# Expert stage of a fused four-layer kernel: GpSimd sends a pair's answers two pairs later, between the second and the third of its four products

## The chip, the cores and the metric

One core of one Trainium2 chip runs the whole program as one launch. The metric is the device time in microseconds (us). The kernel before took 1860.36 us, the median of two runs (1860.02 and 1860.7).

## The reference

Four sublayers follow each other, each `x = layernorm(x + f(x))`, all in fp32 on x of 4 x 1024 x 256: gated linear attention with decay, a mixture of experts, attention that keeps the 32 largest scores of each row, and a feed-forward layer with weights and inputs rounded to FP4. The change lies in the second one:

```python
E, H, I, TOP_K = 8, 256, 1024, 2
probs = softmax(x @ gate_w.T)                 # 4096 tokens, 8 experts
w, idx = top_k(probs, TOP_K); w = w / w.sum(-1)
combine = zeros((T, E)).at[arange(T)[:, None], idx].add(w)
def step(acc, inputs):                        # over the 8 experts
    gup, dn, ce = inputs                      # 2I x H, H x I, T
    g, u = split(x @ gup.T, 2, axis=-1)
    acc = acc + ce[:, None] * (silu(g) * u @ dn.T)
```

The fourth sublayer rounds its three weight matrices to FP4 in blocks of 16. That rounding needs nothing from the layers before it, and this kernel does it inside the expert stage.

## The kernel before, in words

The tokens are sorted by expert into slots of 128 in the DRAM tensor `dispatch`. The expert stage (`stage_experts`) works on 30 **pairs** (`NBLK = 30`), blocks of 256 slots (`TB = 2` tiles of 128) that share one expert's weights, and then on 8 single tiles. All matrix products are split in two parts each: a value is cut to a coarse part (`_hi`, a cast on ScalarE) and a rest (`_lo`, a subtraction), and three products replace one. There is no scheduler: each engine runs the instructions of its own function in the order written, and semaphores hold them together.

In each pair:

- **TensorE** does four up groups (`up`: `NG = 4` groups, each 12 matmuls for gate_ps and 12 for up_ps), four transposes for the next pair (`turn`), then the down products (`down`, 48 matmuls on y_ps). gate_ps and up_ps have two buffers each, so group 2 waits for what VectorE made of group 0: its gate products for `silu`, its up products for `h_lo`.
- **ScalarE** does the tanh of each group (L1626), the cut of h (L1593), the cut of the next pair's up weights `up_hi`, four pieces (L1580), the cut of x (L1587), at the pair's end the two copies y_ps to `y_out` (L1640), and then the next pair's `down_hi` (L1598). `y_out` has one buffer, so the first copy of pair i waits until the answers of pair i-1 have landed: `act.wait_ge(stored, i * TB * 16)`.
- **VectorE** does silu (L1712), the product with up_ps (L1717), the rest `h_lo` (L1665) for each group, then `x_lo` (L1659). Behind them stands one third of the FP4 rounding of a piece of a weight matrix (`round_fp4`, nine steps in three **thirds**, so the thirds take turns from pair to pair). The thirds are: first L1685, L1687, L1689; **second** L1691, L1694, L1697; **last** L1699, L1701, L1703. Pieces of the gate and up matrices are 88 x 512 and fill pairs 0 to 23; those of the down matrix are 128 x 352, from pair 24 on.
- **GpSimd** does, for pair i: the ids (L1787), four rests `up_lo` (L1773, "products" in the words of the title; each needs ScalarE's `up_hi` of the same piece), the two indirect DMAs that write the answers of a pair from `y_out` to `by_token` (`hand_back`, L1793, which waits for `y_free`, ScalarE's copies), and the rest `down_lo` (L1780, which needs `down_hi`). It works one pair ahead of TensorE.
- **SyncE** loads the weights: each half of `up_raw` after two of the `up_lo` are done, `down_raw` after `down_lo`.

Of the kernel before, what the change touches and what calls it, by code (L numbers as in the profile page):

```python
# [38 lines left out]
NBLK = (NSUB - NS) // 2  # L39
# [1283 lines left out]
def stage_experts(nc, g, block):  # L1323
# [5 lines left out]
    with ExitStack() as ctx:  # L1329
# [11 lines left out]
        NG = NMF // G  # L1341
# [426 lines left out]
        @block.gpsimd  # L1768
        def _(pool):
            def rest_up(i, n):  # L1770
                pool.wait_ge(up_hi_done, i * NG + n + 1)
                tiles = slice(n * G, (n + 1) * G)
                nc.gpsimd.tensor_tensor(up_lo[:, tiles, :],  # L1773
                                        up_raw[:, n * G * PIECE:(n + 1) * G * PIECE].rearrange(
                                            "p (m n) -> p m n", m=G),
                                        up_hi[:, tiles, :].bitcast(F32), ALU.subtract).then_inc(up_lo_done, 1)

            def rest_down(i):
                pool.wait_ge(down_hi_done, i + 1)
                nc.gpsimd.tensor_tensor(down_lo[:, :, :], down_raw[:, :].rearrange("p (m n) -> p m n", m=NMF),  # L1780
                                        down_hi[:, :, :].bitcast(F32), ALU.subtract).then_inc(down_lo_done, 1)

            def take_ids(i):
                pool.wait_ge(xs_in, i * 16 + 16)
                if i >= 4:
                    pool.wait_ge(stored, (i - 3) * TB * 16)
                nc.gpsimd.tensor_copy(ids[:, i % 4, :], xs[:, :, DM]).then_inc(ids_taken, 1)  # L1787

            def hand_back(i):
                pool.wait_ge(ids_taken, i + 1)  # L1790
                pool.wait_ge(y_free, i * TB + TB)
                for t in range(TB):
                    nc.gpsimd.indirect_dma_start(  # L1793
                        out=g.by_token, in_=y_out[:, t, :], in_offset=None,
                        out_offset=bass.IndirectOffsetOnAxis(ap=ids[:, i % 4, t:t + 1], axis=0)
                    ).then_inc(stored, 16)

            def take_single(s):
                pool.wait_ge(xs1_in[s % 2], (0 if s % 2 else LOADS) + s // 2 * 16 + 16)
                nc.gpsimd.tensor_copy(ids_single[:, s:s + 1], xs[:, s % 2, DM:DM + 1]).then_inc(ids_taken, 1)  # L1800

            def hand_back_single(s):
                pool.wait_ge(ids_taken, NBLK + s + 1)
                pool.wait_ge(y_free, OUTS + s + 1)
                nc.gpsimd.indirect_dma_start(
                    out=g.by_token, in_=y_out[:, s % 2, :], in_offset=None,
                    out_offset=bass.IndirectOffsetOnAxis(ap=ids_single[:, s:s + 1], axis=0)
                ).then_inc(stored1[s % 2], 16)

            nc.gpsimd.indirect_dma_start(  # L1810
                out=g.by_token, in_=g.zero_rows[:, :], in_offset=None,
                out_offset=bass.IndirectOffsetOnAxis(ap=g.early_ids[:, EARLY - 1:EARLY], axis=0)
            ).then_inc(g.early_stored, 16)
            for i in range(NBLK):
                take_ids(i)
                for n in range(NG):
                    rest_up(i, n)
                if i:
                    hand_back(i - 1)
                rest_down(i)  # L1820
            take_single(0)
            hand_back(NBLK - 1)
            for s in range(NS):
                if s + 1 < NS:
                    take_single(s + 1)
                hand_back_single(s)
# [1043 lines left out]
```

## Time and profile before

| | |
|---|---|
| median of two runs | 1860.36 us |
| the profiled execution | 1859.84 us |
| its span in the trace | 1858.1 us |
| TensorE busy | 1740.7 us, 94% |
| VectorE busy | 1327.3 us, 71% |
| GpSimd busy | 1091.6 us, 59% |
| first `up_lo` (L1773), last answers of a pair sent (L1793) | at 517.5 us, at 1073.2 us |

The span is what the engines' records cover; 1.7 us lie around it. TensorE's busy time counts overlapping matmuls, so 94% means that it has few holes, not that it is at its peak. GpSimd's 59% is an average over the program: in the slices of the expert pairs the page gives it 8 or 9 tenths.

### The profile page before, as it was taken

The page shows a single profiled execution, that of the slowest core. Times are in us where ns is not written, and L with a number is a line of the kernel's source. Part 1 is how long each engine was busy: PE and PEld are TensorE (multiplying, and loading weights), DVE is VectorE, ACT ScalarE, POOL GpSimd, SP SyncE. Part 2 cuts the span into 40 slices and gives each one's busy share as a digit, 9 for nine tenths or more (in the row PEclk, how much of TensorE's full clock was granted, in tenths as well). Part 3 has the DMA queues.
Part 4 walks back from the last instruction along what each step waited for, and adds up shares of the span by engine and source line. Part 5 has one row for each costly group of instructions (what it writes and reads, how often), then busy time and mean ns, then how long its engine had stood idle before and what let it go on. Part 6 is the DMA issues. An engine that isn't in the chain of part 4 may idle for free.

```text
span 1858.1 us, 31698 instructions
## 1 busy us (share of the span) xinstructions
PE 1740.7 (94%) x11050; PEld 1476.5 (79%) x11050; DVE 1327.3 (71%) x2976; ACT 835.9 (45%) x1457; POOL 1091.6 (59%) x877
## 2 busy tenths in 40 slices
PE   4999999999979999999999999697899999999985
PEld 3888888888879999999999998584566666666663
DVE  4566666667536666666666632758899999999973
ACT  5332333432146666666666511453444444444442
POOL 2344444554478989898898711101466666666674
PEclk9999999999979999999999999798999999999997
DMA  3001111113366565665656593410000000000000
GB/s 125 12 24 47 35 35 35 35 35 112 120 215 214 198 215 189 207 206 192 212 201 217 202 360 141 156 46 1 1 1 12 1 12 13 1 12 12 12 1 23
DMA packets 53569, 180.67 MB, mean 97 GB/s; under 512 B 7414, under 2 KB 27510, under 8 KB 38358
## 3 DMA queue, kind: packets, MB, share of 16 engines
q1 hardware_dynamic: 46982, 161.49, 25.6%
q0 software_dynamic: 6480, 17.83, 2.6%
q8 instruction: 57, 0.93, 0.2%
q14 instruction: 50, 0.41, 0.1%
HBM read 155.96 MB, written 24.42 MB: 97 GB/s over the span
## 4 chain that ended last, share of the span: by engine, by line
PE 36%; DVE 23%; issue 9%; POOL 2%; DMA 1%; ACT 0%; DVEq 0%; POOLq 0%; SPq 0%; ACTq 0%
DVE scores_left L2198 6%; PE up_ps L1490 4%; DVE best L2192 3%; PE y_ps L1512 3%; PE y_ps L1508 3%; PE y_ps L1510 3%; PE up_ps L1493 3%; PE up_ps L1492 3%; PE gate_ps L1490 2%; PE gate_ps L1493 2%; PE gate_ps L1492 2%; DVE own_ps L2230 2%; DVE up_ps L1717 2%; PE up_ps L1544 2%; PE gate_ps L1544 2%
## 5 line engine op out<-in xcount | busy, mean ns | idle before, releaser
L1773 POOL TENSOR_TENSOR up_lo<-up_raw,up_hi 128x1024 fp32r<-128x1024 f32 x120 | 284.0, 2395 | 3.2 <-ACT up_hi L1580 3.1
L1712 DVE SCALAR_TENSOR_TENSOR silu<-tanh,gate_ps 128x512 f32<-128x512 f32 x120 | 82.5, 688 | 129.5 <-ACT tanh L1626 129.5
L2421 POOL TENSOR_SCALAR hm<-hm 128x704 f32<-128x704 f32 x32 | 63.2, 1975 | 156.0 <-ACT hm L2686 156.0
L1490 PE MATMUL up_ps<-x_hi,up_hi 128*128 128x256 f32 x480 | 142.3, 297 | 6.2 <-DVE h_lo L1665 3.8
L1780 POOL TENSOR_TENSOR down_lo<-down_raw,down_hi 128x2048 fp32r<-128x2048 f32 x30 | 138.5, 4616 | 0.7
L1508 PE MATMUL y_ps<-down_hi,h_hi 128*128 128x256 f32 x480 | 138.5, 289 | 0.0
L1490 PE MATMUL gate_ps<-x_hi,up_hi 128*128 128x256 f32 x480 | 135.7, 283 | 1.5 <-DVE x_lo L1659 1.5
L1493 PE MATMUL up_ps<-x_hi,up_lo 128*128 128x256 f32 x480 | 135.8, 283 | 0.0
L1512 PE MATMUL y_ps<-down_hi,h_lo 128*128 128x256 f32 x480 | 135.7, 283 | 0.0
L1510 PE MATMUL y_ps<-down_lo,h_hi 128*128 128x256 f32 x480 | 135.5, 282 | 0.0
L1492 PE MATMUL up_ps<-x_lo,up_hi 128*128 128x256 f32 x480 | 135.4, 282 | 0.0
L1493 PE MATMUL gate_ps<-x_hi,up_lo 128*128 128x256 f32 x480 | 135.1, 281 | 0.0
L1492 PE MATMUL gate_ps<-x_lo,up_hi 128*128 128x256 f32 x480 | 134.9, 281 | 0.0
L1580 ACT CAST up_hi<-up_raw 128x1024 fp32r<-128x1024 f32 x120 | 127.0, 1060 | 10.3 <-PEq L510 5.5
L2466 PE MATMUL score_ps<-k,q 128*128 128x512 f32 x256 | 122.4, 604 | 0.0
L1626 ACT ACTIVATE tanh<-gate_ps 128x512 f32<-128x512 f32 x120 | 71.7, 598 | 105.7 <-PE gate_ps L1493 105.7
L2192 DVE MAX8 best<-scores_left 128x8 f32<-128x1024 f32 x96 | 115.9, 1207 | 0.3
L2198 DVE MATCH_REPLACE8 scores_left<-best,scores_left 128x1024 f32<-128x1024 f32 x96 | 116.0, 1209 | 0.0
L2495 PE MATMUL out_ps<-v,keptT 128*128 128x256 f32 x512 | 115.7, 379 | 0.0
L2495 PEld LDWEIGHTS out_ps<-v,keptT 128*128 128x128 f32 x512 | 97.3, 190 | 19.2 <-issue 1.4
L1717 DVE SCALAR_TENSOR_TENSOR up_ps<-silu,up_ps 128x512 f32<-128x512 f32 x120 | 83.5, 696 | 36.5 <-PE up_ps L1493 33.9
L2570 PE MATMUL out_ps<-w_downT,hqT 128*128 128x256 f32 (+1 forms) x384 | 100.6, 406 | 5.7 <-ACT hqT L2662 3.2
(424 smaller groups left out, 5290.0 us busy)
## 6 DMA issues: line engine op xcount, KB each, us to landing
up_raw<-in_gupT SPq DMA_DIRECT2D x66, 1024.0 KB, 5.2
down_raw<-in_downT SPq DMA_DIRECT2D x33, 1024.0 KB, 4.9
y_back<-by_token SPq DMA_DIRECT2D x8, 1024.0 KB, 5.3
xs<-dispatch SPq DMA_DIRECT2D x30, 260.0 KB, 2.7
up_one<-in_gupT SPq DMA_DIRECT2D x6, 1024.0 KB, 7.3
xT<-in_xT SPq DMA_DIRECT2D x8, 512.0 KB, 3.7
xin<-in_x SPq DMA_DIRECT2D x8, 512.0 KB, 3.4
up_two<-in_gupT SPq DMA_DIRECT2D x4, 1024.0 KB, 7.2
```

The costliest lines, as they stand in the source:

```text
L1490: nc.tensor.matmul(out, up_hi[:, m, cols], x_hi[:, d, :], start=(d == 0), stop=False)
L1492: nc.tensor.matmul(out, up_hi[:, m, cols], x_lo[:, d, :], start=False, stop=False)
L1493: mm = nc.tensor.matmul(out, up_lo[:, m, cols], x_hi[:, d, :], start=False, stop=(d == KD - 1))
L1508: nc.tensor.matmul(out, h_hi[:, m, cols], down_hi[:, m, :], start=(m == 0), stop=False)
L1510: nc.tensor.matmul(out, h_hi[:, m, cols], down_lo[:, m, :], start=False, stop=False)
L1512: mm = nc.tensor.matmul(out, h_lo[:, m, cols], down_hi[:, m, :], start=False, stop=(m == NMF - 1))
L1580: nc.scalar.copy(up_hi[:, n * G:(n + 1) * G, :], up_raw[:, n * G * PIECE:(n + 1) * G * PIECE].rearrange("p (m n) -> p m n", m=G)).then_inc ...
L1773: nc.gpsimd.tensor_tensor(up_lo[:, tiles, :], up_raw[:, n * G * PIECE:(n + 1) * G * PIECE].rearrange("p (m n) -> p m n", m=G), up_hi[:, ti ...
L1780: nc.gpsimd.tensor_tensor(down_lo[:, :, :], down_raw[:, :].rearrange("p (m n) -> p m n", m=NMF), down_hi[:, :, :].bitcast(F32), ALU.subtra ...
L2192: nc.vector.max(eight(t, r), now(t, r)).then_inc(found[t % 2], 1)
L2198: nc.vector.match_replace(out=left[:, t % 3, :], in_to_replace=eight(t, r), in_values=now(t, r), imm_value=GONE).then_inc(taken if r == RO ...
L2495: mm = nc.tensor.matmul(out_ps[:, 0:DM], keptT[:, n, :], g.v[:, n * B + t % B, :], start=(n == 0), stop=(n == NC - 1))
```

## The change

In the loop over the pairs, GpSimd's `hand_back` moves from behind the four `up_lo` to between the second and the third, and it sends the answers of pair i-2 where it sent those of pair i-1. Pair 28's answers get a call of their own behind the loop. No instruction is added or removed, and no other engine's code changes.

```diff
             for i in range(NBLK):
                 take_ids(i)
-                for n in range(NG):
-                    rest_up(i, n)
-                if i:
-                    hand_back(i - 1)
+
+                rest_up(i, 0)
+                rest_up(i, 1)
+                if i > 1:
+                    hand_back(i - 2)
+                rest_up(i, 2)
+                rest_up(i, 3)
                 rest_down(i)
+            hand_back(NBLK - 2)
             take_single(0)
             hand_back(NBLK - 1)
```

GpSimd's instructions of the first pairs, before (L1773 are the four `up_lo`, L1793 the two DMAs with the answers of one pair, L1780 `down_lo`):

```order
L1787 CAST ids<-xs 128x2
L1773 TENSOR_TENSOR up_lo<-up_raw,up_hi 128x1024 x4
L1780 TENSOR_TENSOR down_lo<-down_raw,down_hi 128x2048
L1787 CAST ids<-xs 128x2
L1773 TENSOR_TENSOR up_lo<-up_raw,up_hi 128x1024 x4
L1793 DMA by_token<-y_out,ids 8202x256 x2
L1780 TENSOR_TENSOR down_lo<-down_raw,down_hi 128x2048
```

And now, the third pair's instructions, the first with DMAs among them:

```order
L1787 CAST ids<-xs 128x2
L1773 TENSOR_TENSOR up_lo<-up_raw,up_hi 128x1024 x2
L1793 DMA by_token<-y_out,ids 8202x256 x2
L1773 TENSOR_TENSOR up_lo<-up_raw,up_hi 128x1024 x2
L1780 TENSOR_TENSOR down_lo<-down_raw,down_hi 128x2048
```

The DMAs stood directly ahead of `down_lo`; now two `up_lo` and `down_lo` follow each other with nothing between them.

GpSimd's instructions at the end of the pairs and the start of the single tiles (L1800 and L1805 are their ids and answers), now:

```order
L1773 TENSOR_TENSOR up_lo<-up_raw,up_hi 128x1024 x2
L1780 TENSOR_TENSOR down_lo<-down_raw,down_hi 128x2048
L1793 DMA by_token<-y_out,ids 8202x256 x2
L1800 CAST ids_single<-xs 128x1
L1793 DMA by_token<-y_out,ids 8202x256 x2
```

The first of the two L1793 here stood ahead of the last `down_lo` before.

## Rows read from the trace of the kernel before

**Rows 1.** Busy time by window (us), and what TensorE waits for there

```profile
600.00:960.00 360.00, 357.70 (x2942) 349.66 (x2942) 242.47 (x338) 223.90 (x340) 321.90 (x160) 1.00 0.60 202
...
PEld up_ps L1490 <- DVE h_lo L1665: 10.3, 40, 0.3
```

**Rows 2.** Timeline of GpSimd (start us, us, engine, line)

```profile
713.09 4.61 POOL L1780 TENSOR_TENSOR down_lo<-down_raw,down_hi 128x2048 fp32r<-128x2048 f32 x1
717.64 0.18 POOL L1787 CAST ids<-xs 128x2 uint32<-128x2 f32 x1
717.78 9.47 POOL L1773 TENSOR_TENSOR up_lo<-up_raw,up_hi 128x1024 fp32r<-128x1024 f32 x4
728.92 1.00 POOL L1793 DMA_INDIRECT by_token<-y_out,ids  x1 [1.67 <-ACT y_out L1640]
730.22 0.96 POOL L1793 DMA_INDIRECT by_token<-y_out,ids  x1 [0.31 <-issue]
```

**Rows 3.** Timeline of ScalarE, one pair's end and the next one's

```profile
709.94 1.91 ACT L1598 CAST down_hi<-down_raw 128x2048 fp32r<-128x2048 f32 x1
...
727.07 0.37 ACT L1640 COPY y_out<-y_ps 128x256 f32<-128x256 f32 x1 [2.53 <-PE y_ps L1512]
...
728.06 1.91 ACT L1598 CAST down_hi<-down_raw 128x2048 fp32r<-128x2048 f32 x1
```

**Rows 4.** Timeline of VectorE, the start of a pair

```profile
712.38 0.69 DVE L1712 SCALAR_TENSOR_TENSOR silu<-tanh,gate_ps 128x512 f32<-128x512 f32 x1 [2.59 <-ACT tanh L1626]
...
714.55 0.69 DVE L1712 SCALAR_TENSOR_TENSOR silu<-tanh,gate_ps 128x512 f32<-128x512 f32 x1 [0.75 <-ACT tanh L1626]
715.42 0.70 DVE L1717 SCALAR_TENSOR_TENSOR up_ps<-silu,up_ps 128x512 f32<-128x512 f32 x1 [0.19 <-PE up_ps L1493]
```

**Rows 5.** Timeline of VectorE, a second third of the rounding

```profile
724.98 2.83 DVE L1691 TENSOR_TENSOR wa<-raw_gate,wover 88x512 f32<-88x512 f32 x1
...
728.29 0.42 DVE L1697 TENSOR_SCALAR wm<-wm 88x512 f32<-88x512 f32 x1
```

**Rows 6.** Timeline of VectorE, a last third of the rounding

```profile
688.74 2.85 DVE L1699 TENSOR_TENSOR wa<-wa,wm 88x512 f32<-88x512 f32 x1
691.63 0.69 DVE L1701 TENSOR_TENSOR wa<-wa,wm 88x512 f32<-88x512 f32 x1
692.35 0.69 DVE L1703 TENSOR_TENSOR raw_gate<-wa,wscale 88x512 f32 x1
```

**Rows 7.** VectorE and GpSimd, second third in an earlier pair

```profile
562.00 3.13 DVE L1691 TENSOR_TENSOR wa<-raw_gate,wover 88x512 f32<-88x512 f32 x1
...
559.83 4.76 POOL L1773 TENSOR_TENSOR up_lo<-up_raw,up_hi 128x1024 fp32r<-128x1024 f32 x2
```

**Rows 8.** VectorE and GpSimd, last third of the down matrix

```profile
1017.75 0.53 DVE L1703 TENSOR_TENSOR raw_down<-wa,wscale 128x352 f32<-128x352 f32 x1
...
1012.02 4.74 POOL L1773 TENSOR_TENSOR up_lo<-up_raw,up_hi 128x1024 fp32r<-128x1024 f32 x2
```

**Rows 9.** Timelines of GpSimd and VectorE in a later stage

```profile
1172.84 0.50 POOL L1893 TENSOR_TENSOR away<-mv,minus_one 128x4 f32<-128x4 f32 x1 [13.46 <-DVE vare L1946]
...
1173.20 0.68 DVE L1961 TENSOR_TENSOR wk_lo<-wk1T,wk_hi 128x512 fp32r<-128x512 f32 x1
```

**Rows 10.** Timelines: GpSimd's start behind its own product, and behind ScalarE

```profile
272.93 1.06 POOL L1271 DMA_INDIRECT dispatch<-rows,slot_u  x1 [0.29 <-POOL rows_again L1261]
...
540.67 1.05 ACT L1580 CAST up_hi<-up_raw 128x1024 fp32r<-128x1024 f32 x1
...
541.79 2.40 POOL L1773 TENSOR_TENSOR up_lo<-up_raw,up_hi 128x1024 fp32r<-128x1024 f32 x1 [0.89 <-ACT up_hi L1580]
```

**Rows 11.** L1793 from 600 to 960 us, issue to landing

```profile
DMA to landing us min/median/max: 2.6/3.5/4.1
```

**Rows 12.** TensorE's longest stall in a pair, and the window after it

```profile
536.48 0.58 PE L1490 MATMUL up_ps<-x_hi,up_hi 128*128 128x256 f32 x1 [3.77 <-DVE h_lo L1665]
...
535.50:542.30 6.80, 5.82 (x27) 5.82 (x28) 3.78 (x7) 4.24 (x8) 5.92 (x4) 0.50 0.27 92
```

## The prediction

> **What bounds the kernel now.** I read the windows first, then TensorE's waits, then one pair engine by engine. From 600 to 960 us TensorE is busy 357.70 of 360 us at the full granted clock, and the only thing it waits for is `h_lo`, 40 times 0.26 us, two in each of 20 pairs [rows 1]. So TensorE sets the pace, and a pair lasts 18.12 us (`down_hi` starts at 709.94 and at 728.06 [rows 3]). GpSimd is busy 321.90 us and never among what TensorE waits for: its idle time is the 1.67 us before it sends a pair's answers, while it waits for ScalarE's copies [rows 2]. Removing that wait therefore gives TensorE nothing. The 0.26 us in front of `h_lo` come from TensorE's own groups through VectorE, which the change leaves alone. A gain is excluded except for noise.
>
> What can be lost hangs on a third thing in the rows. The rounding steps on VectorE take far longer than their size when GpSimd subtracts: the first step of a second third takes 2.83 us, from 724.98 to 727.81, its sister steps 0.69 [rows 5, 6]. GpSimd's four `up_lo` end at 727.25 [rows 2]. The step waited for them and ran in 0.56 us after. An earlier pair shows more: there the step began at 562.00, while GpSimd was in its second-last `up_lo`, the last one followed without a hole, and the step took 3.13 us, until 565.13, 0.54 after the last `up_lo` ended at 559.83 + 4.76 = 564.59 [rows 7]. **VectorE does not get in between two GpSimd subtractions that follow without a hole.** silu and the product with `up_ps`, which read one operand from PSUM, keep 0.69 and 0.70 us while `down_lo` runs from 713.09 to 717.70 [rows 2, 4].
>
> **What the change moves, step by step.** Before, the rounding ran out in the hole that GpSimd's wait and its two DMAs made between the last `up_lo` (ends 727.25) and `down_lo` (713.09 in the pair before, so 731.21 here): 3.96 us. Now the DMAs stand earlier, and the hole is only what GpSimd waits for `down_hi`. How long?
>
> GpSimd starts 0.08 us behind ScalarE (540.67 + 1.05, then 541.79 [rows 10]). `down_hi` ends at 709.94 + 1.91 = 711.85 [rows 3], so `down_lo` starts at 711.93. From there: ids after 4.55, the first `up_lo` 0.14 later (717.64 - 713.09, 717.78 - 717.64 [rows 2]), two `up_lo` 4.76 [rows 7], 0.29 to the first DMA when nothing holds it [rows 10], 1.00 + 0.31 + 0.96 for the two [rows 2], 0.03 to the next, two more `up_lo` 4.76. Sum 16.80: the last ends at 728.73. `down_hi` is ready at 728.06 + 1.91 + 0.08 = 730.05. **The hole is 1.32 us.**
>
> A second third starts its last step 1.04 us after GpSimd's last `up_lo` (728.29 - 727.25) and ends it at 1.46 [rows 2, 5]. So it gets in, and holds `down_lo` up by 0.15 us. (With the DMA 0.3 us slower it would not: a rival, below.) That delay goes round GpSimd's loop: in the next pair, the one with the last third, its last `up_lo` ends 16.80 after a later start, and the hole is 1.32 - 0.15 = 1.17 us. That third runs 0.56 after `up_lo`, then 0.69 more, and its last step L1703 starts 0.76 after the first one's end (692.35 - 691.59 [rows 6]), 1.31 us after the last `up_lo`. GpSimd asks at 1.17, while L1701 runs, and takes over when that ends. **L1703 then waits for the whole `down_lo`, 4.61 us.**
>
> The price: in clock of that pair, the last `up_lo` ends at 728.73 + 0.15 + 18.12 = 747.00, `down_lo` runs from 748.28 to 752.89, L1703 ends 0.55 later at 753.44. silu of the next pair was due at 712.38 + 2 x 18.12 = 748.62 and starts at 753.46: 4.84 late. VectorE idles 0.75 and 0.19 us before it gets to the first `h_lo` [rows 4]; that cover is used up, and `h_lo`, for which TensorE waits already, comes 4.84 - 0.94 = **3.9 us late**. From there on each engine is late alike.
>
> How often: one pair in three. A first third has one such short step, which is done 0.1 us after the last `up_lo`, and GpSimd is back at its place. With the down matrix the last step starts earlier, 1017.75 - (1012.02 + 4.74) = 0.99 after the last `up_lo` [rows 8]; I let these pass. Gate and up have 8 pieces, so 8 pairs: 8 x 3.9 = 31.2 us.
>
> The clock: after TensorE stood 3.77 us in the second pair, the granted clock was 0.50, 1.2 GHz, for 6.8 us [rows 12]. So each of the 8 stalls may bring the same. Half the clock for 6.8 us costs at most 3.4 us and at least nothing (it may fall on a hole: my stall is in two parts, before group 2's gate products and before its up products). No row shows this pattern; I take the middle, 1.7. 8 x 1.7 = 13.6 us.
>
> Sum against the profiled execution: 1859.84 + 31.2 + 13.6 = 1904.6. It lies 0.5 us under the median of the runs; with that, **1905 us**. The bounds of the clock give 1891 and 1919.
>
> What I cost at nothing: the DMAs between the second and third `up_lo` hold the later two by 2.6 us, but TensorE works one pair behind and never waits for GpSimd [rows 1]. SyncE's load of the second half of `up_raw` waits for the fourth `up_lo`, now 728.73 for 727.25, 1.5 us later; ScalarE cuts its third piece, the first from that half, only after two groups of the next pair. `down_raw`'s load and the ids come earlier. ScalarE's copy waits for the previous pair's answers, whose second DMA now starts at about 722.98 and lands 2.6 to 4.1 us later [rows 11], by 727.1; the copy starts at 727.07 [rows 3]. Covered by 0.6 us at the median. At the end, pair 28's answers leave one `down_lo`, 4.61 us, later than before, and the copies that need their landing come at the end of pair 29, most of a pair on.
>
> The Trainium skill ("SBUF — State Buffer", section "Who interferes with whom") says of the ports that VectorE and GpSimd share that whoever issues first holds them for the whole instruction, and that a VectorE instruction with two SBUF inputs contends with a GpSimd instruction that reads SBUF. The 2.83 and 3.13 us agree. By that rule GpSimd, which asks 0.14 us before L1703, wins, and the sum stands; a handover in VectorE's favour would make it 1860.
>
> **The rivals.** (a) *Nothing changes, 1860.* The margin is 0.14 us. If L1703 slips in behind L1701, `down_lo` starts 0.7 us late, a first third comes next, and all is made good. For it: VectorE's steps follow within 0.03 us. In a later stage GpSimd waited during a VectorE subtraction, ended at 1173.34, and the VectorE one that began at 1173.20 took its usual 0.68 [rows 9]: GpSimd did get its turn at the boundary, but that operation had 4 elements. This speaks for my forecast in the order and leaves doubt on who is held.
> (b) *More pairs, slower still.* Before, the first DMA started 0.86 us after ScalarE had gone on from its copies to `down_hi` (728.92 against 728.06 [rows 2, 3]), 0.57 more than my 0.29. Should it cost that much now, the hole is 0.75 us, under the 1.04 at which a second third starts its last step. Then 16 pairs pay 5.6: 1860 + 90 = 1950. It decides from a hole below 1.04.
> (c) *The answers land too late.* In the old place the DMAs met the same loads. If the second took 2 us beyond the 3.5, the copy, `down_hi` and tanh would be 1.4 us late, 0.5 over VectorE's cover of 0.94, in 28 pairs: 14 us, 1874. A longer hole would spare the 8 pairs.
> (d) *The change does nothing because the order is not what it says*: the order of GpSimd's instructions shows the move.
>
> **How the numbers follow.** My case 0.62 (1891 to 1919), (a) 0.22 (1858 to 1864), (b) 0.10 (1920 to 1955), (c) 0.05 (1865 to 1890), a gain 0.01. The range takes in the first, (a) and (c): 1858 to 1920; my case's own is 1891 to 1919. Runs of this kernel differ by 0.7 us, but 2% is what I count as a change: 1897.6. Above lie all of (b) and about 0.7 of my case: 0.53. Within: 0.45. Faster by 2%: 0.02 at most, since nothing that TensorE waits for goes away.
>
> **What would show it.** L1703 at 4.6 us and more on eight pairs of gate and up, `up_ps` waiting 1 us and more for `h_lo` in the pair after, PEclk below 1 in the windows of the pairs, and `down_lo` idle before it by 1.3 us or less. Wrong if L1703 stays at 0.69 (a), or L1697 grows to 5 us (b), or `y_out` waits for a DMA (c).

## The result, and the profile after

The changed kernel took 1919.31 us, the median of two runs (1910.87 and 1927.75), against 1860.36 before: a ratio of 1.0319, 95% interval 1.0293 to 1.0344. It is slower, and lies inside the range that was given, at its upper end (0.3 us above the range of the forecast's own case, 1891 to 1919). The profiled execution took 1927.75 us with a span of 1926.0, 67.9 us more than before. Nearly all of it lies in the pairs: from the first `down_hi` of the stage to the last, 531.7 us before (521.60 to 1053.31) and 597.5 now (523.38 to 1120.83), 65.7 more. From 600 to 960 us a pair lasts 20.4 us on the mean, for 18.1.

First the windows and the waits, to set against [rows 1]. The windows row has, after the window and its length, busy time and count of TensorE, its weight loads, VectorE, ScalarE and GpSimd, then the granted clock, the DMA share and GB/s:

```profile
600.00:960.00 360.00, 322.24 (x2621) 312.44 (x2621) 253.48 (x298) 192.38 (x299) 283.08 (x141) 1.00 0.55 181
...
ACT y_out L1640 <- DMA by_token<-y_out,ids: 113.7, 18, 7.3
DVE silu L1712 <- ACT tanh L1626: 68.3, 52, 4.1
POOL down_lo L1780 <- ACT down_hi L1598: 65.5, 17, 4.8
...
PE gate_ps L1490 <- DVE silu L1712: 21.5, 17, 2.2
PE up_ps L1490 <- DVE h_lo L1665: 15.3, 17, 0.9
```

TensorE has lost 35 of its 357.70 busy us, at an unchanged granted clock of 1.00. The new wait that stands on top is one that the kernel before does not have at all: ScalarE's copies to `y_out` wait for the landing of the previous pair's answers, 113.7 us in 18 pairs, 6.3 each. Behind it, in a row, wait everybody whom a late ScalarE holds up: `down_lo` for `down_hi`, `silu` for tanh, TensorE for `silu` and for `h_lo`.

GpSimd in one pair, to set against [rows 2]:

```profile
714.66 4.58 POOL L1780 TENSOR_TENSOR down_lo<-down_raw,down_hi 128x2048 fp32r<-128x2048 f32 x1 [3.12 <-ACT down_hi L1598]
719.19 0.19 POOL L1787 CAST ids<-xs 128x2 uint32<-128x2 f32 x1
719.33 4.77 POOL L1773 TENSOR_TENSOR up_lo<-up_raw,up_hi 128x1024 fp32r<-128x1024 f32 x2
724.24 1.00 POOL L1793 DMA_INDIRECT by_token<-y_out,ids  x1
725.54 0.96 POOL L1793 DMA_INDIRECT by_token<-y_out,ids  x1 [0.30 <-issue]
726.53 4.75 POOL L1773 TENSOR_TENSOR up_lo<-up_raw,up_hi 128x1024 fp32r<-128x1024 f32 x2
734.66 4.59 POOL L1780 TENSOR_TENSOR down_lo<-down_raw,down_hi 128x2048 fp32r<-128x2048 f32 x1 [3.38 <-ACT down_hi L1598]
```

And ScalarE, to set against [rows 3]:

```profile
712.13 0.65 ACT L1640 COPY y_out<-y_ps 128x256 f32<-128x256 f32 x2 [5.60 <-DMA by_token<-y_out,ids]
712.66 1.92 ACT L1598 CAST down_hi<-down_raw 128x2048 fp32r<-128x2048 f32 x1
...
732.13 0.65 ACT L1640 COPY y_out<-y_ps 128x256 f32<-128x256 f32 x2 [5.86 <-DMA by_token<-y_out,ids]
732.66 1.92 ACT L1598 CAST down_hi<-down_raw 128x2048 fp32r<-128x2048 f32 x1
```

These rows close into a ring. The copies start at 712.13, `down_hi` ends at 714.58, `down_lo` runs from 714.66, the ids follow at 719.19, two `up_lo` from 719.33, the second DMA starts at 725.54, its answers land about 6.5 us later, and the next copies start at 732.13. **The pair lasts 20.0 us because that is how long the ring is**: 13.4 us from the copies to the second DMA, and 6.6 from there to the next copies. TensorE is no part of it. Other pairs have the same 13.4 and another landing: copies at 875.74, second DMA at 889.13, next copies at 897.14, a ring of 21.4 us.

The second DMA's landing is what differs. SyncE's queue in the same stretch, after (`x2` stands for two loads, the last one's issue ends where the row ends):

```profile
723.94 0.40 SPq L1412 DMA_DIRECT2D xs<-dispatch  x1
725.24 6.54 SPq L1421 DMA_DIRECT2D up_raw<-in_gupT  x2
```

and before:

```profile
722.21 0.40 SPq L1412 DMA_DIRECT2D xs<-dispatch  x1
723.53 4.22 SPq L1421 DMA_DIRECT2D up_raw<-in_gupT  x2
```

In the new place the second DMA (725.54) starts 0.3 us behind the issue of a load of 1 MB (725.24). In the old place the two DMAs (728.92 and 730.22 [rows 2]) started 1.5 and 2.8 us behind the last such issue (727.42), and landed after 3.8 and 3.0 us. It is the nearness of the two that counts, not which is ahead. In the first pair whose copies wait for answers the load (563.24) is issued 0.5 us behind the start of the second DMA, these answers still take 6.1 us, and the copies wait for them:

```profile
562.74 0.96 POOL L1793 DMA_INDIRECT by_token<-y_out,ids  x1 [0.30 <-issue]
...
563.24 5.75 SPq L1421 DMA_DIRECT2D up_raw<-in_gupT  x2
...
568.90 0.65 ACT L1640 COPY y_out<-y_ps 128x256 f32<-128x256 f32 x2 [4.73 <-DMA by_token<-y_out,ids]
```

From 600 to 960 us, the trace's summary for L1793, in the order of [rows 11]:

```profile
DMA to landing us min/median/max: 4.2/5.5/7.9
```

L1703, the step that the prediction saw waiting 4.6 us, takes 0.69 us in every pair of gate and up, as before the change. Its third starts with a long wait, but the hole behind the last `up_lo` is wide, 3.12 us:

```profile
706.96 5.14 DVE L1699 TENSOR_TENSOR wa<-wa,wm 88x512 f32<-88x512 f32 x1
712.14 0.69 DVE L1701 TENSOR_TENSOR wa<-wa,wm 88x512 f32<-88x512 f32 x1
712.86 0.69 DVE L1703 TENSOR_TENSOR raw_gate<-wa,wscale 88x512 f32 x1
```

So two theories went into the experiments. **A**: a ring through the landing of the answers, which is late because the DMAs meet the load. **B**, the recorded one: the short hole. It could not act here, since A keeps the hole wide, but it should appear once A is taken away.

### The profile page after: what moved, and what is told of

It reads as the page before. It is cut to its first block, busy times and chain, and to the rows that moved or that the text cites. A ratio compares the mean times of both kernels' runs of the same rounds, so it can differ in the third digit from the quotient of the medians.

```text
span 1926.0 us, 31698 instructions
## 1 busy us (share of the span) xinstructions
PE 1748.9 (91%) x11050; PEld 1478.5 (77%) x11050; DVE 1384.1 (72%) x2976; ACT 830.3 (43%) x1457; POOL 1089.4 (57%) x877
## 4 chain that ended last, share of the span: by engine, by line
POOL 23%; DVE 19%; issue 17%; PE 12%; DMA 2%; ACT 1%; POOLq 0%; SPq 0%; DVEq 0%; ACTq 0%
POOL up_lo L1773 11%; POOL down_lo L1780 7%; DVE scores_left L2202 5%; DVE best L2196 3%; POOL by_token L1793 3%; DVE own_ps L2234 2%; PE up_ps L1544 1%; PE gate_ps L1544 1%; PE y_ps L1555 1%; DVE tanh L2283 1%; DVE ha L2240 1%; DVE h L2290 1%; PE qk_ps L1976 1%; PE qk_ps L1978 1%; PE qk_ps L1977 1%
## 5 line engine op out<-in xcount | busy, mean ns | idle before, releaser
L1773 POOL TENSOR_TENSOR up_lo<-up_raw,up_hi 128x1024 fp32r<-128x1024 f32 x120 | 285.3, 2404 | 4.5 <-ACT up_hi L1580 3.8
L1780 POOL TENSOR_TENSOR down_lo<-down_raw,down_hi 128x2048 fp32r<-128x2048 f32 x30 | 137.4, 4581 | 111.2 <-ACT down_hi L1598 111.2
L1490 PEld LDWEIGHTS up_ps<-x_hi,up_hi 128*128 128x128 f32 x480 | 90.7, 189 | 44.6 <-DVE h_lo L1665 44.6
L1490 PEld LDWEIGHTS gate_ps<-x_hi,up_hi 128*128 128x128 f32 x480 | 90.7, 189 | 39.4 <-issue 37.6
```

The costliest lines, as they stand in the source:

```text
L1490: nc.tensor.matmul(out, up_hi[:, m, cols], x_hi[:, d, :], start=(d == 0), stop=False)
L1773: nc.gpsimd.tensor_tensor(up_lo[:, tiles, :], up_raw[:, n * G * PIECE:(n + 1) * G * PIECE].rearrange("p (m n) -> p m n", m=G), up_hi[:, ti ...
```

## Experiments

### Two buffers for the answers

The wait is taken from ScalarE, while every DMA stays where the change put it. The edit, without the bookkeeping of a second semaphore and of the loop's parity:

```diff
-        y_out = sb("y_out", [P, TB, DM])
+        y_out = sb("y_out", [P, 2, TB, DM])
...
-                act.wait_ge(stored, i * TB * 16)
+                act.wait_ge(stored1[buf], sent * TB * 16)
```

> The changed kernel with two buffers of y_out, so that ScalarE's copies wait for the answers of pair i-2 and not of pair i-1. Theory A (the late landing): in the changed kernel the copies wait for the landing of the previous pair's answers (126.9 us in 20 pairs), and that wait closes a loop landing, copies, down_hi, down_lo, ids, two up_lo, two DMAs of 20.4 us. With a second buffer nobody waits for the landing, though it still takes 6 to 7 us: 1860 us, pairs of 18.1 us. Theory B (the recorded one, the short hole): without the wait the hole before down_lo shrinks from 3.1 to 1.3 us, so L1703 waits for down_lo in 8 pairs, 4.6 us each: 1891 to 1919 us, if A is right too. If neither holds it stays at 1910 to 1928 us.

Measured: 1864.42 us, ratio 1.0016 (1.0007 to 1.0026). Of the 59 us all but 4 are gone. The landing is shorter than in the changed kernel (4.2/5.5/7.9), but still later than in the kernel before (2.6/3.5/4.1):

```profile
DMA to landing us min/median/max: 2.5/4.0/6.6
```

A landing of up to 6.6 us costs nothing when nobody waits for it. In this kernel, too, the load follows the second DMA (746.35, load at 747.03), and these answers take 4.1 us. So the wait of the copies is the cause, and the lag and the place as such are not. There remain 4 us.

### The load issued later

The other end of the same theory: why the answers land late. Only SyncE changes. The first half of `up_raw` is loaded after the third `up_lo` instead of the second; the second half after the fourth, as before:

```diff
-                    sp.wait_ge(up_lo_done, i * NG - NG + (k + 1) * NG // 2)
+                    sp.wait_ge(up_lo_done, i * NG - NG + k + 3)
```

> The changed kernel, in which SyncE loads the first half of up_raw only after the third up_lo instead of the second, some 2.4 us later, so that the answers' DMAs are under way before it is issued. Theory A1 (the answers wait behind the 1 MB load that is issued 0.3 us ahead of their second DMA): they land about 3 us after the second DMA's start instead of 6.2 to 7.9, the copies don't wait, 1860 us. With theory B on top: 1891 to 1919 us with L1703 at 4.6 us in 8 pairs. Theory A2 (the landing is late for another reason, such as the 260 KB load of xs just ahead): landing stays at 6 to 8 us and the time at 1910 to 1928 us.

Measured: 1865.64 us, ratio 1.0027 (1.0017 to 1.0037). GpSimd and SyncE in one pair:

```profile
745.16 0.99 POOL L1793 DMA_INDIRECT by_token<-y_out,ids  x1
746.46 0.96 POOL L1793 DMA_INDIRECT by_token<-y_out,ids  x1 [0.30 <-issue]
...
745.83 0.40 SPq L1412 DMA_DIRECT2D xs<-dispatch  x1
750.03 0.34 SPq L1421 DMA_DIRECT2D up_raw<-in_gupT  x1
...
DMA to landing us min/median/max: 2.5/2.9/3.8
```

The 260 KB load of xs (745.83) is issued 0.6 us ahead of the second DMA, nearer than in the changed kernel (1.6 us: 723.94 and 725.54); the 1 MB load comes at 750.03, 3.6 us behind it. The landing is back at 2.9 us. So it is the 1 MB load, not xs and not the place in GpSimd's order, that makes the answers late.

### The answers ahead of all four products

```diff
-                rest_up(i, 0)
-                rest_up(i, 1)
                 if i > 1:
                     hand_back(i - 2)
-                rest_up(i, 2)
-                rest_up(i, 3)
+                for n in range(NG):
+                    rest_up(i, n)
```

> Answers of pair i-2 sent ahead of the first up_lo instead of between the second and third: the place alone is moved, the lag of two pairs kept. Theory A: the DMAs start two up_lo, 4.8 us, earlier, beside the load of down_raw; even if they land 7 us after the second DMA's start, that is some 2 us before the copies want y_out: no wait, 1860 us. With theory B on top: the hole before down_lo is 1.3 us again, L1703 waits for down_lo in 8 pairs, 1891 to 1919 us. If a lag of two pairs costs by itself, above 1900 us with y_out waiting for the DMA.

Measured: 1864.51 us, ratio 1.0020 (1.0009 to 1.0031). The answers now land 4.5 to 5.4 us after issue, beside the load of `down_raw`, and that is early enough. The lag of two pairs costs nothing either.

This run also shows what most of the last 4 us are; the two before it have the same single case, in the same pair (5.05 and 5.03 us). Here are the durations of L1703, VectorE's last step of a last third (ns, minimum, median, maximum), and the pair with the maximum, VectorE and GpSimd, then two starts of `down_hi` around it:

```profile
L1703 DVE TENSOR_TENSOR raw_gate<-wa,wscale x4: 686/688/5061, 586.5 to 752.9; 88x512 f32 x3, 88x512 f32<-88x512 f32 x1
L1703 DVE TENSOR_TENSOR raw_up<-wa,wscale x4: 686/686/687, 807.3 to 970.4; 88x512 f32 x4
...
585.79 0.69 DVE L1701 TENSOR_TENSOR wa<-wa,wm 88x512 f32<-88x512 f32 x1
586.51 5.06 DVE L1703 TENSOR_TENSOR raw_gate<-wa,wscale 88x512 f32<-88x512 f32 x1
...
586.45 4.58 POOL L1780 TENSOR_TENSOR down_lo<-down_raw,down_hi 128x2048 fp32r<-128x2048 f32 x1 [1.25 <-ACT down_hi L1598]
...
584.46 1.91 ACT L1598 CAST down_hi<-down_raw 128x2048 fp32r<-128x2048 f32 x1
...
606.17 1.91 ACT L1598 CAST down_hi<-down_raw 128x2048 fp32r<-128x2048 f32 x1
```

Theory B happens, once. `down_lo` starts at 586.45, 1.25 us after the last `up_lo`, L1703 asks 0.06 us later and waits for all of it. The pair lasts 606.17 - 584.46 = 21.7 us instead of 18.1: 3.6 us, nearly the whole remainder. The hole is short here because the pairs at the start last 17.94 us (`down_hi` at 566.52 and 584.46) and the later ones 18.12. In a later pair the hole is 1.47 us and the order is the other way round:

```profile
752.95 0.69 DVE L1703 TENSOR_TENSOR raw_gate<-wa,wscale 88x512 f32 x1
...
753.10 5.01 POOL L1780 TENSOR_TENSOR down_lo<-down_raw,down_hi 128x2048 fp32r<-128x2048 f32 x1 [1.47 <-ACT down_hi L1598]
```

L1703 asks first, takes its 0.69, and `down_lo` is the one that is held, 5.01 us for its usual 4.6. GpSimd has room for that.

### The lag alone

```diff
-                rest_up(i, 0)
-                rest_up(i, 1)
+                for n in range(NG):
+                    rest_up(i, n)
                 if i > 1:
                     hand_back(i - 2)
-                rest_up(i, 2)
-                rest_up(i, 3)
                 rest_down(i)
```

> Answers of pair i-2 in the old place, between the fourth up_lo and down_lo: the lag alone. Theory A: the loop from landing to landing now holds four up_lo: 13.3 us plus 4.8 plus the landing after the second DMA's start. With 2.9 us as in the kernel before it is 21.0 us (1941 us in all), with 4.5 us, if it lands when the load issued 1.4 us ahead of it ends, 22.6 us (1985 us), with 7 us 25.1 us (2056 us). So slower than the change. A theory in which only the new place hurts gives 1860 us.

Measured: 2025.62 us (2023.61 to 2027.62), ratio 1.0886 (1.0864 to 1.0907). The old place with the new lag is far worse than the change, as a ring with four `up_lo` in it must be. Pairs last 22.9 to 25.7 us, most of them under 24, and the time lies between the 1985 and 2056 us worked out. The wait on top among those that go back to a DMA, and the window:

```profile
ACT y_out L1640 <- DMA by_token<-y_out,ids: 133.7, 15, 9.4
...
600.00:960.00 360.00, 297.86 (x2225) 289.72 (x2226) 177.74 (x258) 166.79 (x257) 247.00 (x121) 0.91 0.47 153
```

Here, unlike in the changed kernel, TensorE's stalls bring the granted clock down too: 0.91 on the mean of its two levels, 1.2 and 2.4 GHz. From 600 to 960 us it is 1.00 in the changed kernel, with stalls of up to 2.2 us; here they reach 4.3 us.

### The hole made 0.3 us shorter

Theory B had one case to stand on. This run, built on the kernel of the third experiment, makes more of them. `spare` is a buffer that nobody reads:

```diff
+                for k in range(2):
+                    nc.gpsimd.tensor_copy(spare[:, k, :], xs[:, :, DM])
                 nc.gpsimd.tensor_copy(ids[:, i % 4, :], xs[:, :, DM]).then_inc(ids_taken, 1)
```

> The kernel of e3 with two idle copies of 128 x 2 ids more per pair on GpSimd (0.14 to 0.2 us each; nobody reads them). In e3 the hole before down_lo was 1.46 us in all pairs with a last third but one, and L1703, which starts 1.31 us after the last up_lo, passed; in pair 2 the hole was 1.25 us, L1703 took 5.06 us and that pair 21.7 us instead of 18.1. Theory B (a hole under 1.31 us makes L1703 wait for down_lo): the copies take the hole to 1.1 to 1.2 us, so all 8 last thirds of gate and up are caught: seven more times 3.6 us, 1864.5 + 25 = 1890 us. If the 5.06 us of pair 2 had another cause (the start of the loops, say), 0.3 us more on an engine that nobody waits for changes nothing: 1864 us.

Measured: 1891.0 us, ratio 1.0174 (1.0157 to 1.0191), 1 us from what was expected. The step (L1704 in this kernel) and its neighbour on GpSimd:

```profile
L1704 DVE TENSOR_TENSOR raw_gate<-wa,wscale x4: 4939/4959/4977, 584.7 to 758.4; 88x512 f32 x3, 88x512 f32<-88x512 f32 x1
L1704 DVE TENSOR_TENSOR raw_up<-wa,wscale x4: 4941/4948/4965, 816.4 to 990.2; 88x512 f32 x4
L1704 DVE TENSOR_TENSOR raw_down<-wa,wscale x4: 524/525/529, 1047.6 to 1162.0; 128x352 f32<-128x352 f32 x4
...
642.56 4.98 DVE L1704 TENSOR_TENSOR raw_gate<-wa,wscale 88x512 f32 x1
...
642.40 4.59 POOL L1781 TENSOR_TENSOR down_lo<-down_raw,down_hi 128x2048 fp32r<-128x2048 f32 x1 [1.16 <-ACT down_hi L1599]
...
600.00:960.00 360.00, 337.70 (x2768) 329.05 (x2767) 267.07 (x317) 208.47 (x319) 307.78 (x187) 1.00 0.59 190
```

All eight last thirds of gate and up wait, none of the down matrix, just as the prediction counted them. Two idle copies on an engine that nobody waits for cost 26 us, because they take the hole from 1.46 to 1.16 us and the step asks at 1.31. The granted clock stays at 1.00 through these stalls.

The Trainium skill ("SBUF — State Buffer", section "Who interferes with whom") says that of VectorE and GpSimd whoever issues first gets the shared pair of ports for the whole instruction. The three cases above, GpSimd ahead by 0.16 us and by 0.06 us, VectorE ahead by 0.15 us, agree.

### The place alone

```diff
                 rest_up(i, 0)
                 rest_up(i, 1)
-                if i > 1:
-                    hand_back(i - 2)
+                if i:
+                    hand_back(i - 1)
                 rest_up(i, 2)
                 rest_up(i, 3)
                 rest_down(i)
-            hand_back(NBLK - 2)
```

> Answers of pair i-1, as before, between the second and third up_lo: the new place without the lag. Theory A: the copies have most of a pair until they need y_out, so ScalarE doesn't wait for the DMA; but GpSimd now waits for the copies with two up_lo and down_lo behind it. Worked out: copies done at 728.2, DMAs until 731.2, two up_lo until 736.0, down_lo until 740.6, 0.7 us after TensorE starts the down products, and SyncE's second half of up_raw is asked for at 736.0 instead of 727.4 and lands after ScalarE wants it at 739.0. Pairs of 18.9 to 20.5 us: 1882 to 1927 us, with TensorE or ScalarE waiting for down_lo or up_raw and not for by_token. If the place alone is harmless: 1860 us; if the place alone makes the answers land late and the copies wait for them: as the change, with y_out waiting for the DMA.

Measured: 1881.85 us, ratio 1.0118 (1.0101 to 1.0135), at the lower end of what was worked out, with pairs of 18.8 us (DMA at 737.09 and at 755.90). The waits from 600 to 960 us:

```profile
ACT up_hi L1580 <- DMA up_raw<-in_gupT: 46.3, 20, 2.7
POOL by_token L1793 <- ACT y_out L1640: 44.9, 19, 2.4
...
PEld gate_ps L1490 <- POOL up_lo L1773: 8.7, 19, 0.5
PEld y_ps L1508 <- POOL down_lo L1780: 8.5, 19, 0.5
...
744.09 4.59 POOL L1780 TENSOR_TENSOR down_lo<-down_raw,down_hi 128x2048 fp32r<-128x2048 f32 x1
...
748.73 0.39 PE L1508 MATMUL y_ps<-down_hi,h_hi 128*128 128x256 f32 x1 [0.21 <-POOL down_lo L1780]
...
754.75 0.37 ACT L1640 COPY y_out<-y_ps 128x256 f32<-128x256 f32 x1 [0.34 <-PE y_ps L1512]
...
755.90 1.00 POOL L1793 DMA_INDIRECT by_token<-y_out,ids  x1 [2.37 <-ACT y_out L1640]
```

No copy waits for an answer. Instead GpSimd stands in front of the DMAs for the copies, with two `up_lo` and `down_lo` queued behind it, and now TensorE waits for GpSimd: its weight loads 17 us in 19 pairs, 0.9 each, while the pairs are 0.7 us longer. This too is a ring, another one: from the DMA at 737.09 over two `up_lo` to `down_lo` (744.09), TensorE's down products (748.73), the second copy (754.75) and the next DMA (755.90) it is 18.8 us, the length of the pair. The lag is what frees the new place from this wait, and the single `y_out` is what makes the lag expensive: of the change's two halves each costs by itself, 22 and 165 us, and together 60.

### The change once more

The same kernel again, beside the last two.

> The changed kernel itself, beside the others. Its two runs were 16.9 us apart, where the kernel before moves by 0.7. Theory A: its time is set by a loop through the landing, and the landing moved by 1.7 us from pair to pair (6.2 to 7.9), so runs should spread by 10 us and more around 1910 to 1928, with the copies waiting for the DMA in every pair.

Measured: 1920.34 us (1912.02 to 1920.67), ratio 1.0313 (1.0288 to 1.0338). The spread is that of the first two runs, 9 to 17 us, where the kernel before spread by 6 us over 22 runs beside the first four experiments. That fits a time set by landings. In this run's profile the stretch from the copies to the second DMA is 13.4 us as before (728.19 to 741.61, 747.68 to 761.07), and the one from there to the next copies is 6.1 us in one pair and 7.6 in the next. What moves the landing from pair to pair and from run to run stays open.

## Why the prediction was right and wrong, step by step

- **What bounds the kernel, and that nothing can be gained**: right. TensorE set the pace before, and the three kernels of the first three experiments, in which GpSimd no longer waits for the copies, are none of them faster than the kernel before.
- **The time**: 1905 was forecast and 1919 measured, and the sign was right. But the likeliest case was not the one that happened: its two terms, 31.2 us for L1703 and 13.6 for the clock, were both nothing here. The slowdown of 59 us came by rival (c), which was given 0.05 and 14 us. That a forecast of 45 us by another way came this near is luck.
- **The failed step** is the one under "what I cost at nothing": ScalarE's copy waits for the previous pair's answers, which start at about 722.98 and land 2.6 to 4.1 us later, "covered by 0.6 us at the median". That landing time was read where the DMAs stood before [rows 11], behind a load that had been under way for 1.5 us. In the new place a load of 1 MB is issued from 0.5 us after the start of the second one (the first such pair) to 0.3 us before it (the later ones), and in the pairs read it takes 6.1 to 7.9. The trace had the meeting: SyncE's first load was issued at 723.53, 0.55 us after the time worked out for the DMA. "In the old place the DMAs met the same loads" treated a meeting as all or nothing, and not as a question of how near the two are.
- **The price of that rival** had a second gap. It let the delay run into VectorE's cover of 0.94 us and stop there. But the delay comes round: the late copies delay `down_hi`, that delays GpSimd's next DMAs, and these the next copies. Such a ring must be summed by itself and set against the pair: 13.4 + 3.5 = 16.9 us fits into 18.1, 13.4 + 6.6 = 20.0 does not. All terms but the landing were in the prediction. Its remark that a longer hole would then spare the 8 pairs came true (3.12 us).
- **The hole before `down_lo`** was worked out as 1.32 us, and with the delay from the second third as 1.17. Measured, it is 1.46 and 1.47. The gap between an `up_lo` and a DMA was taken as 0.29 us from another stage [rows 10]; here it is 0.14 (719.33 + 4.77 = 724.10, DMA at 724.24). That is the whole error, and it is as large as the margin of 0.14 us. With it, once the landing is out of the way, 1 pair is caught and not 8.
- **The mechanism of L1703**: right in kind, though the changed kernel itself does not show it. In the fifth experiment it waits for the whole `down_lo` when GpSimd asks first, it hits last thirds of the gate and up matrices only, and it costs 3.6 us each where 3.9 was worked out.
- **The clock**: 13.6 us were put down for it and nothing came. In the fifth experiment the stalls of this kind leave the granted clock at 1.00 (600 to 960 us).
- **Rivals (b) and (d)** didn't occur. (a), 1860, is nearly what is left (1864 to 1866) when the landing is taken out of the way.

## What to carry to other kernels

Where a transfer is moved, read its landing time against what is issued beside it at the new place; the time at the old one need not hold there. Where a step is moved later or a lag is added over a single buffer, follow the wait round to itself, sum the ring, and compare it with the period. A margin of a tenth of a microsecond, summed from seven rows, is a coin to be tossed: it should widen the range of cases, not pick the likeliest.

## What was new about the hardware

- The answers of one DMA (128 KB) landed 2.9 us after issue with no large load near them, and up to 7.9 us with a 1 MB load issued 0.3 us earlier. In both kernels they then come in shortly after that load (725.24 + 6.4 and 725.54 + 6.5; 727.42 + 5.1 and 730.22 + 3.0), as if they were served behind it. But being ahead does not save them: started 0.5 us ahead of a load they took 6.1 us, and landed 1.5 us before it (563.24 + 7.1). How the two share the way was not tried apart from moving the load.
- A DMA on GpSimd starts 0.14 to 0.16 us after its own subtraction ended, and 0.29 us in another stage.
- 0.3 us more on an engine with room to spare cost 26 us, because a step on VectorE then asked 0.16 us behind its `down_lo` and waited for the whole of it, in 8 pairs.
